# Statistics of the first two batches of raw rows, taken within the first LayerNorm

## The diff under test

For each of the batches 10 to 13 of the first LayerNorm, VectorE takes the statistics of three chunks of raw rows behind that batch's `moments` and `low`, into a buffer of their own. Ahead of the first three it waits until all 48 raw chunks have been gathered. `raw_moments(0)` and `raw_moments(1)` then only aggregate these statistics; the other six raw batches are as before.

```diff
--- before.py
+++ after.py
@@ -56,6 +56,7 @@
 RAW_BATCHES = RAW_GROUPS * CHUNKS // RAW_TILES
 assert RAW_BATCHES * RAW_TILES == RAW_GROUPS * CHUNKS and RAW_BATCHES == SLOTS
 ROW_SLOTS = SLOTS - 1
+EARLY_BATCH, EARLY_STATS = 10, 3
 PAD_GROUPS = (GROUPS * GROUP - EDGES) // GROUP
 assert 0 < PAD_GROUPS < SLOTS
 assert ITERS == RAW_GROUPS * RAW_EVERY + 1 and RAW_EVERY == 4
@@ -120,6 +121,7 @@
         hid_hi, hid_lo = sbuf("hid_hi", 2 * D2, F32R), sbuf("hid_lo", 2 * D2, F32R)
         acc_out = sbuf("acc_out", D2)
         stats, mv = sbuf("stats", 6 * LN_TILES), sbuf("mv", 4)
+        raw_stats = sbuf("raw_stats", 6 * RAW_TILES * 2)
         half, work, rstd = sbuf("half", 2), sbuf("work", 2), sbuf("rstd", 2)
         shift, rstd_up = sbuf("shift", 2), sbuf("rstd_up", 2)
         ln_mv, ln_rstd, ln_nmr = (sbuf(n, 2 * LN_BUFFERS * LN_TILES) for n in ("ln_mv", "ln_rstd", "ln_nmr"))
@@ -168,7 +170,7 @@
             "ln_feature_ready", "ln_hi_ready", "ln_lo_ready"))
         ln_step, moments_ready, ln_scale_step = (sem(n) for n in (
             "ln_vector_step", "ln_moments_ready", "ln_scale_step"))
-        root_ready = sem("ln_root_ready")
+        root_ready, early_step = sem("ln_root_ready"), sem("raw_statistics_step")
         consts, iotas = sem("small_inputs_loaded"), sem("iotas_ready")
         weights_in = [sem(f"expert_weights_loaded_{k}") for k in (0, 1)]
         set_up, counted = sem("vector_setup_step"), sem("group_counts_summed")
@@ -502,11 +504,19 @@
                 lone_wait(ln_step, b + 1)
                 aggregate(k, LN_TILES)
 
-            def aggregate(k, tiles):
+            def aggregate(k, tiles, of=stats):
                 at = 2 * k * LN_TILES
                 for t in range(tiles):
-                    ins = v.bn_aggr(ln_mv[:, at + 2 * t:at + 2 * t + 2], stats[:, 6 * t:6 * t + 6])
+                    ins = v.bn_aggr(ln_mv[:, at + 2 * t:at + 2 * t + 2], of[:, 6 * t:6 * t + 6])
                 ins.then_inc(moments_ready, 1)
+
+            def early_stats(b):
+
+                if b == EARLY_BATCH:
+                    v.wait_ge(row_in[SLOTS - 1], RAW_GROUPS * 16 * CHUNKS)
+                for c in range((b - EARLY_BATCH) * EARLY_STATS, (b - EARLY_BATCH + 1) * EARLY_STATS):
+                    ins = v.bn_stats(raw_stats[:, 6 * c:6 * c + 6], raw_x[:, c * D:(c + 1) * D])
+                ins.then_inc(early_step, 1)
 
             def raw_scales(r, steps):
                 b = LN_BATCHES + r
@@ -520,16 +530,24 @@
                 b = LN_BATCHES + r
                 v.wait_ge(moments_ready, b)
                 v.wait_ge(row_in[SLOTS - 1], RAW_GROUPS * 16 * CHUNKS)
+                early = r < 2
+                if early:
+                    v.wait_ge(early_step, LN_BATCHES - EARLY_BATCH)
+                    v.sem_inc(ln_step, 1)
                 for t in range(RAW_TILES):
                     c = r * RAW_TILES + t
-                    ins = v.bn_stats(stats[:, 6 * t:6 * t + 6], raw_x[:, c * D:(c + 1) * D])
-                    if t == RAW_TILES - 1:
-                        ins.then_inc(ln_step, 1)
+                    if not early:
+                        ins = v.bn_stats(stats[:, 6 * t:6 * t + 6], raw_x[:, c * D:(c + 1) * D])
+                        if t == RAW_TILES - 1:
+                            ins.then_inc(ln_step, 1)
                     if r > 0:
                         raw_scales(r - 1, LN_STEPS_AFTER.get(t, ()))
                 lone_wait(ln_scale_step, (b - LN_BUFFERS + 1) * LN_STEPS)
                 lone_wait(ln_step, b + 1)
-                aggregate(b % LN_BUFFERS, RAW_TILES)
+                if early:
+                    aggregate(b % LN_BUFFERS, RAW_TILES, raw_stats[:, 6 * r * RAW_TILES:6 * (r + 1) * RAW_TILES])
+                else:
+                    aggregate(b % LN_BUFFERS, RAW_TILES)
 
             def raw_low(r):
                 v.wait_ge(hi_ready, LN_BATCHES + r + 1)
@@ -565,7 +583,10 @@
             v.memset(mv[:, :], 0.0).then_inc(parked, 1)
             v.memset(comb_a[:, :], 0.0).then_inc(in_dram, 32)
             v.memset(comb_b[:, :], 0.0).then_inc(stored, 16)
-            over_batches(v, ln_batch)
+            for b in range(LN_BATCHES):
+                ln_batch(b // LN_BUFFERS, b % LN_BUFFERS)
+                if b >= EARLY_BATCH:
+                    early_stats(b)
             last = LN_BATCHES - 1
             lone_wait(feat_ready, (last - LN_BUFFERS + 1) * LN_TILES)
             for s in range(LN_STEPS):
```

## What the kernel has to compute

```python
def _layernorm(x, axis=-1, eps=1e-05):
    m = jnp.mean(x, axis=axis, keepdims=True)
    v = jnp.var(x, axis=axis, keepdims=True)
    return (x - m) / jnp.sqrt(v + eps)

# graph layer
agg = jax.ops.segment_sum(feat[src], dst, num_segments=N_NODES)
h = jax.nn.relu((agg + feat) @ weight1)
# experts: 8, the top 2 of each token, weights from a softmax over tokens @ router_w.T
for e in range(E):
    h = jax.nn.gelu(tokens @ w1[e] + b1[e], approximate=False)
    y = h @ w2[e] + b2[e]
    out = out + combine[:, e:e + 1] * y
# the whole
x = x + _L0_gnn_ref(_layernorm(x, axis=-1), L0_gnn_weight1, src, dst)
x = x + _L0_ffn_ref(_layernorm(x, axis=-1)[None], ...)[0]
```

## The kernel as it stood

| | |
|---|---|
| time, median of 3 runs | 2087.54 us (2086.02 to 2087.89) |
| time of the profiled execution | 2085.78 us |
| its span in the trace | 2083.9 us |
| granted clock of TensorE, mean | 0.986 |
| TensorE busy (matmul) | 1843.4 us, 88% |
| VectorE busy | 1518.3 us, 73% |
| GpSimd busy | 1492.0 us, 72% |
| ScalarE busy | 860.8 us, 41% |
| chain that ended last | PE 45%, POOL 32%, issue 13%, DVE 4%, DMA 3%, ACT 3% |

### One profiled run, no edit

How to read it: one execution, slowest core, us unless ns; L and a number is a source line. 1 busy time by engine, 2 the same in 40 slices (tenths; PEclk the granted TensorE clock), 3 DMA queues, 4 the chain that set the end, 5 groups by cost and what they waited for, 6 DMA issues and landing times.

```text
span 2083.9 us, 54856 instructions
## 1 busy us (share of the span) xinstructions
PE 1843.4 (88%) x13351; PEld 1559.0 (75%) x13352; DVE 1518.3 (73%) x4210; ACT 860.8 (41%) x1796; POOL 1492.0 (72%) x1573
## 2 busy tenths in 40 slices
PE   0036999999999999999999999999899999899898
PEld 0005788788788888888888888878778778778778
DVE  8887777777777777777777777767667667667666
ACT  6854333433333433434434344343333343344334
POOL 7366777777777777777777777777777777777750
PEclk9987999999999999999999999999999999999999
DMA  8854444555444544445444444444444444444430
GB/s 306 318 176 145 144 140 144 143 145 149 140 140 138 147 141 143 140 139 145 138 146 139 138 140 137 144 135 136 138 129 139 138 132 134 136 132 131 136 104 16
DMA packets 211356, 302.29 MB, mean 145 GB/s; under 512 B 89832, under 2 KB 157440, under 8 KB 211328
## 3 DMA queue, kind: packets, MB, share of 16 engines
q0 software_dynamic: 75072, 205.10, 33.6%
q1 hardware_dynamic: 116144, 66.48, 11.0%
q10 hardware_dynamic: 20112, 30.41, 4.2%
HBM read 262.78 MB, written 39.06 MB: 145 GB/s over the span
## 4 chain that ended last, share of the span: by engine, by line
PE 45%; POOL 32%; issue 13%; DVE 4%; DMA 3%; ACT 3%; POOLq 0%; DVEq 0%; SPq 0%; ACTq 0%
POOL arena L420 29%; PE ps_hy L911 15%; PE ps_hy L927 13%; PE sums L879 11%; POOL raw L420 3%; PE ps_t L953 2%; DMA arena<-in_x 2%; PE ps_t L963 1%; ACT normed L1118 1%; PE ps_t L976 1%; ACT ps_hy L1136 1%; DVE stats L525 1%; PE ps_t L941 1%; PE ps_t L944 1%; DVE arena L544 1%
## 5 line engine op out<-in xcount | busy, mean ns | idle before, releaser
L420 POOL DMA_INDIRECT arena<-feature_table,idx x1368 | 1294.0, 946 | 458.8 <-issue 403.5
L1136 ACT ACTIVATE ps_hy<-ps_hy,b_sb 128x256 f32<-128x256 f32 x800 | 324.0, 444 | 988.8 <-PE ps_hy L911 988.8
L879 PE MATMUL sums<-arena,onehot 128*128 128x512 f16 x1704 | 439.3, 388 | 102.2 <-issue 44.8
L613 DVE SCALAR_TENSOR_TENSOR onehot<-node_wide,tile_base,dst_f 128x512 f32 x490 | 358.3, 748 | 133.7 <-PE sums L879 74.0
L722 DVE TENSOR_TENSOR hid_lo<-ps_hy,hid_hi 128x512 fp32r<-128x512 f32 x400 | 275.9, 690 | 228.3 <-ACT hid_hi L1141 221.8
L911 PE MATMUL ps_hy<-tok_hi,w_hi 128*128 128x256 f32 x1600 | 384.2, 321 | 8.0 <-issue 5.9
L879 PEld LDWEIGHTS sums<-arena,onehot 128*128 x1704 | 156.2, 98 | 256.1 <-issue 139.7
L911 PEld LDWEIGHTS ps_hy<-tok_hi,w_hi 128*128 128x128 f32 x1600 | 266.1, 191 | 83.1 <-issue 46.4
L911 PE MATMUL ps_hy<-tok_lo,w_hi 128*128 128x256 f32 x1600 | 322.3, 283 | 0.0
L911 PE MATMUL ps_hy<-tok_hi,w_lo 128*128 128x256 f32 x1600 | 321.3, 282 | 0.0
L927 PE MATMUL ps_hy<-w_hi,hid_hi 128*128 128x256 f32 x1604 | 320.3, 281 | 0.8 <-DVE hid_lo L722 0.8
(11 more groups left out here) (129 smaller groups left out, 1681.1 us busy)
## 6 DMA issues: line engine op xcount, KB each, us to landing
arena<-feature_table,idx POOLq DMA_INDIRECT x1368
out<-acc_out ACTq DMA_DIRECT2D x51, 256.0 KB
arena<-in_x SPq DMA_DIRECT2D x14, 896.0 KB, 7.6
feature_table<-arena ACTq DMA_DIRECT2D x14, 896.0 KB, 7.5
edge_sums<-staged SPq DMA_DIRECT2D x98, 128.0 KB
self_rows<-feature_table SPq DMA_DIRECT2D x49, 256.0 KB
agg<-edge_sums SPq DMA_DIRECT2D x49, 256.0 KB
x<-in_x SPq DMA_DIRECT2D x49, 256.0 KB
```

The costliest lines, as they stand in the source:

```text
L420: pool.indirect_dma_start(into, None, table, bass.IndirectOffsetOnAxis(ap=idx[:, c:c + 1], axis=0)).then_inc(row_in[u], 16)
L613: v.scalar_tensor_tensor(onehot[:, bass.ds(at, CHUNKS * P)].rearrange("p (c n) -> p c n", n=P), node_wide[:, 0:P].unsqueeze(1).to_broadcas ...
L879: mm = pe.matmul(sums[:, bass.ds(b, 2 * D)], onehot[:, bass.ds(a + j * P, P)], row, start=(first and j == 0), stop=False, skip_group_check ...
L1136: g = act.activation(ps_h[e & 1][:, f * P2:(f + 1) * P2], ps_h[e & 1][:, f * P2:(f + 1) * P2], ACT.Gelu, bias=b1_sb[:, e * HALVES + f:e * ...
```

## Forecast, written ahead of the run

Bound by the table stage, then the VectorE and ScalarE raw-batch chain releasing TensorE's second round at about 177.7 us. Table 3.7 us late minus 1.7 us won gives +2.0 us: 2089.8 us, range 2085.8 to 2094.5 us.

## Timing with the edit

The edit hardly moved the run time (+0.23%).

| | before | after |
|---|---|---|
| time, median of 20 runs each | 2087.06 us (2085.61 to 2088.61) | 2093.02 us (2086.50 to 2095.47) |
| ratio, 95% interval | | 1.0023 (1.0016 to 1.0030) |
| profiled execution, span | 2083.9 us | 2092.4 us |
| VectorE busy | 1518.3 us | 1519.0 us |

The kernel became 6.0 us slower, and its times spread over 9 us where they spread over 3 us before. The work is the same: VectorE is busy for as long as it was. Its order and its waits are not.

What follows compares the result with a forecast made beforehand.

Steps and rivals of the forecast that it cites:

- the way it passes on: Late low halves delay loads and stores, then the table's end and TensorE's second round; that shift reaches the end about unchanged.
- the stall: Behind the low halves of batch 8, VectorE stands still at least 4.3 us, until raw rows land at about 79.7 us.
- the delay of the table: End of the table stage 3.7 us late, after batch 11 begins some 5.5 us late and waits elsewhere absorb part.
- the gain from raw batch 1: First round: its six statistics leave VectorE, scale steps between them remain, so about 1.7 us is won.
- The sum: At TensorE's second round: 3.7 - 1.7 = +2.0 us, up to +5 us if the raw rows land later.
- The rival: Rows land soon after 77.5 us, table on time or 1 us early, raw batch 1 gives 1.7 us: 2085 us; no separate chance.

## Afterwards

### Why the prediction was right about the direction and short in the size

**The main cause.** In the first LayerNorm VectorE prepares batches of nodes, which ScalarE scales and stores into a table in device memory. Meanwhile GpSimd gathers 48 chunks of raw rows. The change makes VectorE wait behind batch 10 for all 48 gathers, though the statistics taken early read only chunks of the first 12. In the profile that stall was 7.65 us. With this wait alone added to the kernel before, and no statistic moved, it took 2090.4 us against 2087.3 us on one chip, and 2090.51 us against 2088.28 us on another, where the full change took 2090.74 us. With the full change but a wait for its own 12 chunks it took 2085.7 us, and with the wait for all 48, and the statistics, moved two batches later 2086.7 us, both against 2087.3 us. GpSimd gathers the same rows in all of them.

**Right: that this wait is the price, and the way it passes on.** The forecast was 2089.8 us, in a range of 2085.8 to 2094.5 us, with the raw rows still under way when VectorE asks for them. Measured were 2093.02 us. The delay does go over the late low halves, on which loads and stores hang, to the end of the table, and from there to TensorE's second round of edge groups and the end: the round started 7.1 us later and the span grew by 8.5 us. The 1.4 us between these two were not traced; the execution profiled before lay 1.3 us under the median of its kernel.

**Mis-sized: the stall.** It was put at 4.3 us or more, and measured 7.65 us. The forecast let the last raw gather start at 76.53 us, as in the trace of before, and added 3.15 us, the time from the start of a table gather at 116 us to its use. In the changed kernel the gather started at 73.98 us and landed 9.22 us later. So the start was 2.6 us too late and the latency 6.1 us too short, and the two errors partly cancelled. At 116 us the DMA engines were half idle (0.44 busy from 114 to 120 us in the trace of before), where they were 0.93 busy from 60 to 76 us: the row was of the right operation and from other traffic. The Trainium skill ("DMA: Bandwidth & Descriptors", in "Anatomy of one DMA") gives a DMA a fixed part of about 2.0 us and its bytes at 436 GB/s; for the 128 KB of a gather that would be an estimate of 2.3 us. This case's trace does not agree at this place: 9.22 us under load, 3.15 us in the quieter stretch, and the measurement decides.

A busy stretch alone does not make a gather slow, though. With the wait alone on the first chip the engines were as busy (0.95 from 60 to 76 us), and the last gather, started at 73.08 us, had landed by 77.74 us. What differs is the order. That gather had left GpSimd at 74.02 us, ahead of the load of batch 12 and the store of batch 8, 896 KB each, which are issued at about 75.6 us. In the profile of the change GpSimd was still held by it until 76.39 us, over their start. The DMA view of 78 to 84 us of that trace has a line for the gathers' queue, q0:

```profile
q0 software_dynamic: 48, 0.13, 6.6%
```

All 48 gathers together moved 2304 packets, 48 each, so these are as many as the last gather has, and they moved only from 80 us on, when the load and the store were well under way. In all five profiled executions in which the last gather had not left GpSimd when that load was issued, 48 packets or more of this queue moved after 78 us; in the two in which it had left, none did. Nothing was run to force one order or the other, so this is a pattern of seven traces and not a shown cause.

**Mis-sized: the delay of the table.** Put at 3.7 us, it was 7.6 us (first table gather 120.23 against 112.61 us). The longer stall gives 3.3 us of the difference. The other large part is what waits elsewhere would take up. Beyond the 2.06 us for which batch 12 waited for its load before, the forecast's terms leave 2.3 us to them, mainly to waits of ScalarE for stores, and the trace leaves 0.8 us. The DMA engines ran dry (0.01 busy from 84 to 88 us, 0.96 before), loads and stores then met again, and ScalarE waited 1.98 us for a store at the end where it had waited 1.59 us. Each group of three statistics cost 1.0 us instead of 1.2 us, which gives 0.8 us back.

**Mis-sized: the gain from raw batch 1.** This is the second batch of six raw chunks, handled in the first round of edge groups. Its six statistics were put at 1.7 us gained. From the first table gather to the second round it took 65.1 us before and 64.6 us after: 0.5 us. The other profiles agree: 64.7 us in the three more with the statistics moved, 65.0 and 65.2 us in the two without. ScalarE's first row there, before:

```profile
117.68 2.53 ACT L1100 ACTIVATE ps_hy<-raw,ln_nmr,ln_rstd 128x256 f32<-128x256 f32 x5 [8.36 <-DVE ln_nmr L484]
```

And the timeline of the changed kernel:

```profile
124.89 2.53 ACT L1121 ACTIVATE ps_hy<-raw,ln_nmr,ln_rstd 128x256 f32<-128x256 f32 x5 [7.88 <-DVE ln_nmr L486]
...
127.37 0.28 ACT L1068 ACTIVATE ln_root<-ln_mv,eps_col 128x7 f32<-128x7 f32 x1
127.56 0.55 ACT L1121 ACTIVATE ps_hy<-raw,ln_nmr,ln_rstd 128x256 f32<-128x256 f32 x1
127.78 0.20 DVE L478 RECIPROCAL ln_rstd<-ln_root 128x7 f32<-128x7 f32 x1 [1.16 <-issue]
```

ScalarE starts 4.66 us after the first table gather instead of 5.07 us, so its head start is 0.4 us. VectorE itself comes to the statistics of the third raw batch only 0.8 us earlier than before, seen from that gather: the scale steps, which had stood between the statistics, now take 1.5 us by themselves with 0.45 us of idle time ahead of them. Of these 0.8 us it spends another 0.4 us on waiting for the root of the next batch (1.16 us idle where it was 0.74 us), which ScalarE takes only behind five scaled tiles.

**The sum.** Forecast: 3.7 - 1.7 = 2.0 us at the second round, "up to +5 us if the raw rows land later". Measured in the profile: 7.6 - 0.5 = 7.1 us. The point forecast left out most of that tail; the median over 20 executions lay 3.2 us above it.

**The chances.** Within 0.2% got 77% and slower by over 0.2% got 19%. The 20 runs say 0.23% slower, with an interval of 0.16% to 0.30% that spans that bound; the chance of slower looks too small. On another chip the same kernel was 0.12% slower.

**The rival.** Had the rows landed early, the table would have been on time, with 2085 us. It does not hold for the change. Even where the rows were there by 77.7 us, with the wait alone, the table was 1.5 us late and that execution took 2089.53 us. Its price came close only with the wait narrowed to the 12 chunks: 2085.7 us, which cannot be told apart from the kernel before (ratio 0.9993, 0.9984 to 1.0001).

**Still open.** Once VectorE has stalled, the twelve statistics behind batches 10 to 13 perhaps cost 1.6 us more, by two executions with and one without them. The change lost 6.0 us on its first chip and 2.5 us on another. On the first, 15 of 20 executions took over 2090 us, on the other 6 of 11; whether these are the ones in which the last gather landed late is not shown, as only one of each set was profiled.

### What to carry to other kernels

A wait is priced by the slowest thing that it counts. Before early work is put into a busy loop, look up when the last of the awaited transfers lands in that loop's own traffic, and do not take its latency from a quieter stretch. If the early work needs only the first transfers of a series, give those a semaphore of their own: the Trainium skill ("DMA: Bandwidth & Descriptors", in "Why a DMA increments its semaphore by 16 and not by 1") says that an intermediate value of a semaphore tells nothing of which bytes have landed, so that a smaller count on the shared one is no way out. No run here tried that, but the semaphore of its own removed the loss. And work moved off one engine gains only up to the point at which the next engine binds: of the 1.7 us expected from the moved statistics of one batch, 0.5 us arrived.

### What the runs showed of the hardware

- The landing of the same last gather moves from execution to execution. The stall behind batch 10 was 2.09 us (rows there by 77.7 us) in one profiled run and 7.65, 7.76 and 8.36 us (82.6 to 83.9 us) in three others, and those four executions took 2089.5, 2094.2, 2093.4 and 2093.2 us. The times of the kernels with this wait spread over 6 to 9 us. That alone does not tell them apart: with the wait narrowed to 12 chunks the spread was 6.8 us, and the kernel before spread over 3.0 to 5.7 us.
- Where the landing was late, the last gather was still on GpSimd when a load and a store of 896 KB each were issued (held for 2.41, 2.41 and 2.66 us, to between 75.7 and 76.4 us); where it was early, the gather had left GpSimd at 74.02 us, after 0.94 us.
- A gather that GpSimd starts at 73.98 us can land 9.22 us later, although GpSimd itself was held for only 2.41 us: the duration of the instruction on GpSimd says nothing of how long after it its rows are there.
